# One indirect transfer for two row neighbours in the general path of a deformable convolution

### What is the reference?

```python
y0 = jnp.floor(py); x0 = jnp.floor(px)
ly = py - y0;       lx = px - x0
val = (corner(y0i, x0i, (1 - ly) * (1 - lx)) + corner(y0i, x0i + 1, (1 - ly) * lx)
     + corner(y0i + 1, x0i, ly * (1 - lx)) + corner(y0i + 1, x0i + 1, ly * lx))
val = val * mask[:, :, None]                     # corner() outside the map counts as zero
out = jnp.einsum('bgckhw,ogck->bohw', val, wr) + b_dcn[None, :, None, None]
```

### What was edited?

Per sample and column neighbour x, one indirect transfer reads 32 contiguous floats, which are rows y and y+1 of that column, in place of two transfers of 16 floats. The index tiles lose their y axis. The loop of nine, the weights and the sums stay as they are.

```diff
-        gix = sb("gix", [128, S, 2, 2], U32)
+        gix = sb("gix", [128, S, 2], U32)
...
-        gin = sb("gin", [128, 8, 2, 2], U32)
+        gin = sb("gin", [128, 8, 2], U32)
...
                     for x in range(2):
-                        for y in range(2):
-                            pool.tensor_scalar(gix[:, :, x, y], gfl[:, 0:S], gib[:, 0:1], float(x * G * PADR + y),
-                                               ALU.add, ALU.add)
+                        pool.tensor_scalar(gix[:, :, x], gfl[:, 0:S], gib[:, 0:1], float(x * G * PADR),
+                                           ALU.add, ALU.add)
...
                     with pool.Fori(0, S // 8) as n:
-                        pool.tensor_copy(gin[:].rearrange("p s x y -> p (s x y)"),
-                                         gix[:].rearrange("p s x y -> p (s x y)")[:, bass.ds(n * 32, 32)])
+                        pool.tensor_copy(gin[:].rearrange("p s x -> p (s x)"),
+                                         gix[:].rearrange("p s x -> p (s x)")[:, bass.ds(n * 16, 16)])
...
                         for s in range(8):
                             for x in range(2):
-                                for y in range(2):
-                                    pool.indirect_dma_start(
-                                        gbuf[:, s, x, y], None, fmap,
-                                        bass.IndirectOffsetOnAxis(ap=gin[:, s, x, y:y + 1], axis=0)
-                                    ).then_inc(s_fb, 16)
-                        pool.wait_ge(s_fb, 32 * 16)
+                                pool.indirect_dma_start(
+                                    gbuf[:, s, x].rearrange("p y c -> p (y c)"), None, fmap,
+                                    bass.IndirectOffsetOnAxis(ap=gin[:, s, x:x + 1], axis=0)
+                                ).then_inc(s_fb, 16)
+                        pool.wait_ge(s_fb, 16 * 16)
                         hold(pool, "pool")
-                        pool.inc_swdge_sem([s_fb], [32 * 16], mode="sub")
+                        pool.inc_swdge_sem([s_fb], [16 * 16], mode="sub")
```

### Where does the old version spend its time?

One profiled execution on the slowest core, in us unless ns is written; L12 is line 12 of the kernel. 1 busy time (PEld: TensorE's weight loads), 2 busy tenths in 40 slices (PEclk: granted clock), 3 DMA queues, 4 the chain that ended last, 5 costly groups with the idle time before them and its releaser, 6 DMA issues.

```text
span 12806.4 us, 500910 instructions
## 1 busy us (share of the span) xinstructions
PE 10472.2 (82%) x187900; PEld 7905.2 (62%) x187900; DVE 7819.6 (61%) x11602; ACT 9063.1 (71%) x19604; POOL 6817.9 (53%) x6194
## 2 busy tenths in 40 slices
PE   3678888888888888888888888888888888841888
PEld 2346666666666666666666666666666666631677
DVE  6456666575665667576665756666575756621754
ACT  1357777777777777777777777777777777731788
POOL 0025555656455555655555564655556565566577
PEclk7789999999999999999999999999999999975998
DMA  4235455545545554554555545555555455421454
GB/s 132 58 89 124 122 126 126 124 124 123 126 122 125 125 124 122 125 127 122 125 124 126 124 122 124 123 125 125 125 123 125 123 124 125 122 65 32 121 134 122
DMA packets 1846524, 1512.65 MB, mean 118 GB/s; under 512 B 1006688, under 2 KB 1381984, under 8 KB 1841568
## 3 DMA queue, kind: packets, MB, share of 16 engines
q1 hardware_dynamic: 1834468, 1474.31, 46.7%
q0 software_dynamic: 9216, 2.38, 0.2%
HBM read 1297.68 MB, written 178.25 MB: 115 GB/s over the span
## 4 chain that ended last, share of the span: by engine, by line
PE 44%; DVE 12%; issue 11%; ACT 10%; DVEq 8%; SPq 4%; POOL 3%; POOLq 3%; DMA 2%; ACTq 1%
PE windows L1043 10%; PE bank_small L1000 7%; PE bank_small L1057 5%; DVE bank_post L1552 5%; DVEq L1551 5%; PE windows L1017 4%; PE bank_post L971 3%; DVE prod L1608 3%; PE bank_scores L917 3%; ACT hats L1260 2%; POOL gbuf L772 2%; DVEq L1537 2%; PE bank_scores L926 2%; ACT hats L1264 2%; PE bank_post L967 2%
## 5 line engine op out<-in xcount | busy, mean ns | idle before, releaser
L1608 DVE TENSOR_TENSOR prod<-windows,wy 128x640 f32<-128x640 f32 x4032 | 3294.7, 820 | 2995.6 <-PE windows L1017 2240.6
L695 POOL TENSOR_TENSOR prod<-prod 128x768 f32<-128x768 f32 x1344 | 2468.7, 1837 | 4061.8 <-DVE prod L1608 4059.6
L1043 PEld LDWEIGHTS windows<-fx,hats 64*64 64x64 f32 x129024 | 2651.8, 138 | 1417.4 <-issue 1314.0
L1043 PE MATMUL windows<-fx,hats 64*64 64x80 f32 x129024 | 3312.9, 242 | 190.0 <-issue 61.9
L1260 ACT ACTIVATE hats<-hats,cst 128x512 f32<-128x512 f32 x4032 | 2875.3, 713 | 341.7 <-DMA hats<-sample_columns 287.6
L1264 ACT ACTIVATE hats<-hats 128x512 f32<-128x512 f32 x4032 | 2509.0, 622 | 0.5
L1552 DVE SCALAR_TENSOR_TENSOR bank_post<-xpad,lepw,bank_post 128x448 f32<-128x448 f32 x2688 | 1851.9, 689 | 222.2 <-issue 1.3
L1000 PE MATMUL bank_small<-wom,ofp 128*128 128x216 f32 x8064 | 1751.1, 354 | 65.2 <-ACT rt L1313 64.3
L697 POOL TENSOR_TENSOR prod<-prod 128x384 f32<-128x384 f32 x1344 | 1479.3, 1101 | 197.2 <-issue 7.9
L700 POOL TENSOR_TENSOR val<-prod 128x384 f32<-128x384 f32 x1344 | 1439.9, 1071 | 269.0 <-issue 229.2
L1000 PEld LDWEIGHTS bank_small<-wom,ofp 128*128 128x128 f32 x8064 | 1433.4, 194 | 121.6 <-issue 83.1
(11 more groups left out here) (196 smaller groups left out, 12334.6 us busy)
## 6 DMA issues: line engine op xcount, KB each, us to landing
hats<-sample_columns SPq DMA_DIRECT2D x2688, 336.0 KB
ksel<-k_windows SPq DMA_DIRECT2D x3136, 32.0 KB
vsel<-v_windows SPq DMA_DIRECT2D x3136, 32.0 KB
fx<-map_columns SPq DMA_DIRECT2D x64, 420.0 KB
xpad<-in_x SPq DMA_DIRECT2D x17, 1568.0 KB, 11.4
q_windows<-qb SPq DMA_DIRECT2D x112, 224.0 KB, 3.4
k_windows<-kb SPq DMA_DIRECT2D x112, 224.0 KB, 3.6
v_windows<-vb SPq DMA_DIRECT2D x112, 224.0 KB, 3.2
```

Source lines behind the costliest of these rows:

```text
L695: pool.tensor_tensor(v[:, :, 0:n], v[:, :, 0:n], v[:, :, n:2 * n], ALU.add)
L1043: last[h] = pe.matmul(o[m], hat[:, m], fx[XP * h:XP * h + XP, g, row:row + WR, :].rearrange("p r c -> p (r c)"), start=True, stop=True)
L1608: dve.tensor_tensor(o, x, w.unsqueeze(3).to_broadcast([128, 2, CP * WR, CG]), ALU.mult).then_inc(s_wm, 1)
```

### How long did it take before?

| | before |
|---|---|
| time, median of 3 (lowest to highest) | 12774.33 us (12749.07 to 12783.54) |
| span of the profiled execution | 12806.4 us |
| busy: PE, ACT, DVE, POOL | 82%, 71%, 61%, 53% |
| L772, indirect transfers: busy | 272.6 us |

### Did it help?

Run time went down by 1.5%.

| | before | after |
|---|---|---|
| time, median of 4 (lowest to highest) | 12765.40 us (12749.07 to 12783.54) | 12583.08 us (12568.57 to 12589.10) |
| span of the profiled execution | 12806.4 us | 12576.3 us |
| ratio, 95% interval | | 0.9848 (0.9830 to 0.9866) |

By the medians the kernel became 182.3 us faster, 1.4%; the interval of the ratio allows 171 to 217 us. The median of before now includes one more execution than when the prediction was made.

A forecast was written before the change was run, and what follows sets the result against it. GpSimd issuing indirect transfers in the once-run branch, with all other engines waiting, was taken as the limit. Transfers 182.4 us, index operations 1.2 us and copies about half a microsecond make 184 us: 12774 less 184 gives 12590 us, range 12555 to 12640.

The forecast's parts named there:

- The branch runs once, and it is all on the path that sets the end: GpSimd's branch recomputing one tile ran once, about 11362 to 11774 us; all others wait, so each microsecond saved comes off the end.
- Inside it, issuing the transfers is the limit: In the branch GpSimd's issuing bounds: 1.27 us per transfer, 365 us in all; waiting for data is only 15.6 us.
- The sum, 182.4 us for the transfers, 1.2 us for two index operations and 0.5 us for smaller index copies, together 184 us: In the branch: 144 fewer transfers at 1.27 us, two fewer index operations at 0.60 us, smaller index copies; together 184 us.
- A transfer keeps its duration because it is the cost of preparing 128 entries, one for each partition, and not of bytes: GpSimd's 947 ns per indirect transfer looks like preparing 128 entries, so it stays with 128 bytes per partition instead of 64.
- The case for slower, in which a transfer of 32 floats has 256 entries and costs 2.7 us: GpSimd treats 32 floats as two rows of 16; branch grows some 25 us, time about 12815 us; slower had chance 0.02.
- The pause's own costs stay the same: While the branch stops the other engines the clock is 0.5; the pause still exists afterwards, so TensorE's restart costs the same.
- The shorter code of the other 83 copies of the branch matters little: The 83 copies are jumped over; their shorter code should matter little, as GpSimd's idle time is mostly waits on VectorE.

### Why the forecast of 184 us held, and which of its reasons did not

The main cause: GpSimd issues 144 indirect transfers in place of 288 in the one execution of the general branch, which recomputes a tile when a sample lies outside the usual window. Each costs it about 1.27 us whatever its bytes, and TensorE, VectorE and ScalarE wait meanwhile. In the trace the branch went from 428.5 to 247.1 us and TensorE's stop from 421.7 to 240.3 us, 181.4 us each; the time fell by 182.3 us, from 12765.4 to 12583.1 us. With every transfer of the changed kernel issued a second time into a buffer that nobody reads, the time was 12777.9 us, that of the kernel before (ratio 1.0005, 0.9995 to 1.0015).

**The branch runs once, and it is all on the path that sets the end: right.** It covers only 3% of the span, but the kernels in which it is never taken were 419.4 us (old code) and 242.1 us (new code) faster than those in which it is. GpSimd saved 181.4 us there, and the time fell by 182.3 us; the interval of the ratio allows 171 to 217 us.

**Inside it, issuing the transfers is the limit: right.** The data wait was 15.6 us before and 15.7 us after in nine groups, about 1.7 us each, while the 16 transfers of a group in the changed kernel take GpSimd some 20 us: the earlier ones land while the later ones are issued, and only the last are waited for. In the kernel with half the bytes a transfer landed 2.3 us after its issue (median), while GpSimd was free after 0.94 us. That GpSimd's profiled interval ends before the data has arrived is what the Trainium skill states in "Perfetto Trace Analysis", section "DMA Instruction — SWDGE (GPSIMD)": the end shown is that of the last descriptor's generation. The trace agrees as far as that the data come later, 2.3 against 0.94 us.

**The sum, 182.4 us for the transfers, 1.2 us for two index operations and 0.5 us for smaller index copies, together 184 us: 2.6 us above the 181.4 us by which the branch shrank.** The term that misses most is the transfers. The 92.2 us of idle time ahead of them were spread evenly over 288, but the first transfer of each of the nine groups has more of it (0.78 us in the second group against 0.30 us for its followers), and this part stays. The second group's first two transfers before the change (start, duration, idle time before it):

```profile
11408.54 1.01 POOL L772 DMA_INDIRECT gbuf<-map_columns,gin  x1 [0.78 <-issue]
11409.86 0.94 POOL L772 DMA_INDIRECT gbuf<-map_columns,gin  x1 [0.31 <-issue]
```

With it, 144 transfers less were worth 364.8 - 184.9 = 179.9 us. The index operations gave 2.3 - 1.1 = 1.2 us as forecast, and the smaller index copies 0.1 us (1.9 to 1.8) in place of half a microsecond, for which the forecast had no row. That the time itself fell by nearly the forecast amount is partly luck, as its interval is wider than that; that the branch did is not.

**A transfer keeps its duration because it is the cost of preparing 128 entries, one for each partition, and not of bytes: half wrong, and this is the step that failed.** Bytes do not matter: 944 ns at 64 and at 128 bytes per partition. But entries hardly do either: with 64 partitions in place of 128 a transfer still took 903 ns. It is close to a fixed price per transfer in the sizes tried. What that price consists of stays open: each transfer had 32 packets in every kernel, so it may also be one per packet. The forecast didn't depend on which of the two it was, since the number of entries did not change; a forecast for fewer partitions would have missed. The Trainium skill, "DMA: Bandwidth & Descriptors", section "Anatomy of one DMA — SWDGE (gpsimd) path", lists descriptor generation as "small, variable" and says that many can be emitted before their cost shows. The 41 ns for 64 entries agree with the second. The 903 ns that remain are not small beside the 2.3 us to landing.

**The case for slower, in which a transfer of 32 floats has 256 entries and costs 2.7 us: did not happen.** A transfer of 32 floats took the same 944 ns as one of 16. Its price was also too high, as 64 entries are worth only 41 ns. And its sum was wrong: 144 transfers at 2.7 us are 389 us, 24 us more than the 365 us of before, which gives about 12798 us and not the 12815 us that it named.

**The pause's own costs stay the same: right, to within a few microseconds.** In the pause the granted clock was 0.50 (1.2 GHz) before and after, and behind it TensorE came back nearly alike. The first 10, the next 20, and the 50th to 70th us from its first matmul, before (start and end, length, busy us and instructions of TensorE's matmuls, its weight loads, VectorE, ScalarE and GpSimd, granted clock, share of the DMA engines, GB/s):

```profile
11776.00:11786.00 10.00, 10.00 (x166) 8.71 (x164) 3.86 (x6) 8.22 (x20) 9.11 (x9) 0.80 0.40 96
11786.00:11806.00 20.00, 15.50 (x321) 12.81 (x310) 17.89 (x30) 15.10 (x34) 11.06 (x10) 0.95 0.74 150
...
11826.00:11846.00 20.00, 19.75 (x343) 14.89 (x333) 9.18 (x17) 15.72 (x34) 11.80 (x12) 1.00 0.43 111
```

and after:

```profile
11545.20:11555.20 10.00, 10.00 (x138) 8.64 (x140) 3.86 (x6) 7.72 (x19) 9.05 (x9) 0.76 0.37 94
11555.20:11575.20 20.00, 16.07 (x332) 13.10 (x332) 17.40 (x29) 15.10 (x35) 10.69 (x11) 0.88 0.65 146
...
11595.20:11615.20 20.00, 19.88 (x329) 14.82 (x327) 9.42 (x17) 15.71 (x35) 12.00 (x12) 1.00 0.47 114
```

The clock of the first 30 us was a little lower behind the shorter stop (0.76 and 0.88 against 0.80 and 0.95), and 1.00 from 50 to 70 us in both. It did not stay there: the next 20 us had 0.83 before and 0.91 after, and stretches of 2000 us elsewhere have 0.94 to 0.95.

**The shorter code of the other 83 copies of the branch matters little: not contradicted, open within some 20 us.** With the branch never taken, old and new code took 12353.6 and 12341.0 us, with overlapping intervals. GpSimd's issue time ahead of one of its usual sums fell from 7.3 to 1.7 us there, but it was 0.3 us in the kernel that issues every transfer twice, which has nearly the old amount of code (10.45 MB of instructions moved, against 10.58 and 10.05 MB), so the amount of code alone doesn't set it. And two kernels with the new code's length and nearly its work took 12602.9 us (half the bytes) and 12597.8 us (64 partitions), 15 to 20 us more than the changed kernel, so differences of this size between kernels can't be put down to the code.

### What carries over to other kernels?

A rare branch with almost no share of the span can be worth its full length when every engine waits for it: look in the slices for a hole, and read how long TensorE's first instruction behind it was idle. Count indirect transfers, not bytes or rows: here one cost GpSimd 1.27 us with 8 or 16 KB, and with 64 partitions in place of 128 hardly less, so widen each one and issue fewer. When a loop's idle time is divided over its instructions, keep apart what belongs to each round of the loop, since that part is not saved.

### What was not expected of the hardware?

- An indirect transfer's time on GpSimd is nearly fixed: 944 ns for 128 entries and 903 ns for 64. The queue counted 4608 packets for 144 transfers in both, 32 each, while the bytes halved from 2.37 to 1.19 MB. With 288 transfers it counted 9216, again 32 each.
- Twice the bytes per transfer (6 to 10 GB/s in the branch), or issuing each of these wider transfers twice, left the wait behind a group at 1.7 to 1.8 us.
- After 240 or 422 us without a matmul the granted clock was 0.76 or 0.80 in the first 10 us and 0.88 or 0.95 in the next 20, where usual stretches have 0.95. The cost of the branch in time is TensorE's stop to within the noise of 20 us or more.
